# Attention over 64 heads: a loop of three turns written out as straight code

### What is the reference?

```python
x = x + titans_memory(layernorm(x))          # 16 heads of 8, chunks of 128
x = x + experts(layernorm(x))                # 8 experts, the best 2 of each token
x = x + attention(layernorm(x))              # the stage of the change
x = x + relu_ffn(layernorm(x))               # 128 -> 512 -> 128

def attention(x):                            # H = 16, DK = DV = 64, one key and value head
    q = (x @ Wq + bq).reshape(B, S, 16, 64)  # S = 2048
    k = x @ Wk + bk
    v = x @ Wv + bv
    w = softmax(q @ k.T / 8)
    return (w @ v).reshape(B, S, 1024) @ Wo + bo
```

### Which lines change?

The loop on each engine becomes a loop of the language that writes the program, so that `turn` is an integer: the 48 units of the three turns stand one after the other as straight code, and each wait has a constant value. There is no register arithmetic and no jump in the attention. The functions that tell an integer turn from a register (`follow`, `closing`) give the same answers for turns 0 to 2 as before. The loops of the stages ahead of the attention stay.

```diff
--- before.py
+++ after.py
@@ -232,12 +232,12 @@
         NF = FF // P
         ADDS = STEPS - 1
 
-        def attention(engine, head):
+        def attention(head):
 
 
             for c in range(GROUP):
                 head(0, c)
-            with engine.Fori(0, NB - 1) as turn:
+            for turn in range(NB - 1):
                 for c in range(GROUP, GROUP + HEADS):
                     head(turn, c)
             for c in range(GROUP, 2 * GROUP):
@@ -376,7 +376,7 @@
             place_max(0, 0)
             for b in range(2, NB):
                 swap_keys(b, 1)
-            attention(sp, head)
+            attention(head)
             for b in range(NB):
                 sp.wait_ge(fo_added, b + 1 + FREE["fo_added"])
                 sp.dma_start(ov[:, TPB * b:TPB * (b + 1), :], x[:, TPB * b:TPB * (b + 1), :]).then_inc(y_out, 16)
@@ -558,7 +558,7 @@
                 else:
                     sum_probabilities(turn, c, range(1, SUMMED + 1))
 
-            attention(pool, head)
+            attention(head)
             for b in range(NB - 1):
                 add_b2(b)
             rsqrt_rows(4, NB - 1)
@@ -741,7 +741,7 @@
                                      ACT.Copy).then_inc(v_copied, 1)
             act.wait_ge(kl_ready, NB)
             place_max(0, 0, 1)
-            attention(act, head)
+            attention(head)
             save_output(0, ALL - 1)
 
             def relu(n):
@@ -1137,7 +1137,7 @@
             pair_max(0, 1, 2)
             pair_max(0, 1, 3)
             dve.wait_ge(bo_added, 1)
-            attention(dve, head)
+            attention(head)
 
             last_group = ALL // GROUP - 1
 
@@ -1587,7 +1587,7 @@
             pe.wait_ge(ql_ready, 2)
             for i in range(4):
                 max_pair(0, 1, i)
-            attention(pe, head)
+            attention(head)
             last_group = ALL // GROUP - 1
 
             def ffn_up(n):
```

### What did one profiled run look like?

The page is one execution under the profiler, slowest core; times in us unless marked ns, Lnnn a source line. Parts: engine busy times, 40 slices in busy tenths (PEclk is TensorE's granted clock), DMA queues, the critical chain, the costliest instruction groups (busy, mean ns, idle before and its releaser), DMA issues.

```text
span 1712.6 us, 31797 instructions
## 1 busy us (share of the span) xinstructions
PE 1551.2 (91%) x11432; PEld 700.0 (41%) x11432; DVE 1106.5 (65%) x1610; ACT 950.9 (56%) x1149; POOL 1334.2 (78%) x703
## 2 busy tenths in 40 slices
PE   3899998999799999999998899999899998999988
PEld 2798875666223322332332233233223322333336
DVE  6995556556766667666756676676666667677712
ACT  4000103223477676667766776676677676677752
POOL 5894232111499999999999999999899999999991
PEclk8999998999799999999999999999999999999999
DMA  2101110000101121111112111201211121111100
GB/s 79 38 22 29 40 42 10 19 25 6 28 13 13 16 38 18 16 16 38 13 13 43 13 16 17 41 14 13 40 14 16 17 41 15 15 28 24 16 4 25
DMA packets 61099, 40.54 MB, mean 24 GB/s; under 512 B 28720, under 2 KB 56080, under 8 KB 60944
## 3 DMA queue, kind: packets, MB, share of 16 engines
q1 hardware_dynamic: 60512, 38.30, 13.3%
q10 hardware_dynamic: 432, 0.21, 0.1%
HBM read 25.19 MB, written 4.37 MB: 17 GB/s over the span
## 4 chain that ended last, share of the span: by engine, by line
PE 47%; DVE 22%; DMA 19%; issue 6%; ACT 4%; POOL 1%; DVEq 0%; SPq 0%; ACTq 0%; POOLq 0%
PE ps L1448 14%; DMA minus_max<-maxima 11%; DVE cmax L1032 10%; DMA maxima<-m 8%; PE ps L1389 5%; PE ps L1435 4%; PE ps L1311 3%; DVE qlow L1045 3%; ACT ps L679 3%; DVE osum L1053 2%; PE ps L1261 2%; PE ps L1203 2%; PE ps L1482 2%; PE ps L1468 1%; PE ps L1318 1%
## 5 line engine op out<-in xcount | busy, mean ns | idle before, releaser
L529 POOL TENSOR_TENSOR acc<-acc,pr 128x1024 f32<-128x1024 f32 x382 | 909.3, 2380 | 62.2 <-ACT pr L669 27.5
L1032 DVE TENSOR_REDUCE cmax<-ps 128x1 f32<-128x1024 f32 x512 | 626.3, 1224 | 332.4 <-PE ps L1435 328.1
L669 ACT ACTIVATE pr<-ps 128x1024 f32<-128x1024 f32 x512 | 499.2, 1021 | 221.2 <-PE ps L1411 208.8
L1448 PE MATMUL ps<-pr,vt 128*64 128x512 f32 x2048 | 495.9, 604 | 22.8 <-DVE osum L1053 15.4
L679 ACT ACTIVATE ps<-minus_max 128x1024 f32<-128x1024 f16 x256 | 263.1, 1028 | 134.7 <-DMA minus_max<-maxima 127.9
L1389 PE MATMUL ps<-qhh,khl 64*128 64x512 f16 x1024 | 307.4, 378 | 31.4 <-ACT ps L679 25.2
L1389 PE MATMUL ps<-qhh,klh 64*128 64x512 f16 x1024 | 303.2, 378 | 0.0
L1435 PE MATMUL ps<-khh,qhh 64*128 64x512 f16 x1024 | 205.8, 397 | 33.5 <-DVE cmax L1032 33.0
L1448 PEld LDWEIGHTS ps<-pr,vt 128*64 128x64 f32 x2048 | 127.0, 136 | 252.4 <-issue 176.8
L1389 PE MATMUL ps<-qlow,klh 64*128 64x512 f16 x512 | 193.5, 378 | 0.0
L1389 PE MATMUL ps<-qlow,khl 64*128 64x512 f16 x512 | 193.5, 378 | 0.0
(11 more groups left out here) (183 smaller groups left out, 1919.1 us busy)
## 6 DMA issues: line engine op xcount, KB each, us to landing
minus_max<-maxima SPq DMA_DIRECT2D x64, 128.0 KB, 4.3
share<-inverses SPq DMA_DIRECT2D x14, 512.0 KB, 5.9
qhh<-qhh SPq DMA_DIRECT2D x64, 64.0 KB, 1.9
qlow<-qlow SPq DMA_DIRECT2D x64, 64.0 KB, 1.9
scratch<-ukk SPq DMA_DIRECT2D x32, 96.0 KB, 2.0
sub<-scratch SPq DMA_DIRECT2D x64, 48.0 KB, 1.9
ew<-in_ew SPq DMA_DIRECT2D x24, 128.0 KB, 2.2
x<-in_x SPq DMA_DIRECT2D x4, 256.0 KB, 5.1
```

The lines of the kernel that those rows point to most:

```text
L529: nc.gpsimd.tensor_tensor(acc[:, c % 2, :, :], first, pr[:, j, :, :], ALU.add).then_inc(pool_acc, 1)
L669: nc.scalar.activation(pr[:, j, :, :], ps[:, 2 * (j % 2):2 * (j % 2) + 2, :], ACT.Exp).then_inc(p_ready, 1)
L1032: V.tensor_reduce(cmax[:, c % 2, i // 2, i % 2:i % 2 + 1], ps[:, at:at + 2, :].rearrange("p b c -> p (b c)"), AX.X, ALU.max).then_inc(mx_f ...
L1448: last = mm(ps[DK * a:DK * (a + 1), OB, :], vt[:, t, :], pr[:, t // 2, a, :], start=(t < 2), stop=(t >= KT - 2))
```

### What were the times without the change?

| | before |
|---|---|
| time, median of three runs | 1704.1 us |
| profiled execution, its own time / its span | 1714.35 us / 1712.6 us |
| instructions in the profile | 31797 |
| PE busy | 1551.2 us (91%) |
| DVE busy | 1106.5 us (65%) |
| ACT busy | 950.9 us (56%) |
| POOL busy | 1334.2 us (78%) |
| queue q8, instruction | 93 packets, 1.52 MB |
| queue q14, instruction | 62 packets, 0.51 MB |
| POOL L529, 446 adds of 128x1024 | about 2.38 us each |
| POOL L534, 63 folds of 128x512 | 1.274 us each |

### What was expected?

The prediction took GpSimd to set the pace in the attention. Savings of 6.5 us at the two jumps and 2 us of smaller waits, 8.5 us in all, gave 1695.5 us, range 1682 to 1704 us.

### What happened to the run time?

Change in run time: +0.4%.

The straight code is slower: 1707.73 us (median, 1706.74 to 1709.78) against 1701.07 us (1696.74 to 1704.28) for the loop in the same comparison, a ratio of 1.004 with a 95% interval of 1.0027 to 1.0053. In a later comparison it took 1709.5 us beside 1694.2 us of the kernel before, 1.0096 [1.0074, 1.0119].

What follows compares the result with a forecast made beforehand.

Steps and rivals of the forecast that it cites:

- GpSimd is the limit in the attention: In the attention: GpSimd idles 17.6 us in the loop's first turn, less than TensorE's 23.7 us, so its delays delay the end.
- Every computing instruction and every waited-for value stays: In the attention: the change removes only two jumps back and the register arithmetic of the waits.
- The written-out units' 18.6 us each: Eight heads already written out, 148.84 us together, taken as the measure for the turns' excess, some 20 us over three turns.
- 6.5 us of GpSimd's waits at the two jumps: At the loop's two jumps: GpSimd stands 1.85 us at 908 and 2.22 + 2.41 us at 1214, counted as saved.
- 2 us for smaller waits behind slow register work: In the attention loop: smaller waits behind slow register work, counted as 2 us saved.
- Stalls of about 2.35 us at each finished group: On GpSimd, about twice a turn, where a finished group is projected and transposed: six stalls, 14 us, that stay.
- Instruction fetching does not grow: Instruction queues: 2.03 MB over 31797 instructions is 64 bytes each, so the turns are already fetched anew.
- starved fetching: Straight code starves an engine's fetch oftener: six more TensorE pauses of 3.12 us passed whole to GpSimd, about 1714 us.
- the slower side: Whole kernel: the case of a time slower by over 0.5%, chance 0.09.
- the half per cent of no change: Whole kernel: the case of a time within 0.5% of the kernel before, chance 0.41.

### Why was the prediction wrong?

The main cause of the measured slowdown: each chained add of GpSimd (one that adds to the result of the one before) waits for ScalarE's exponential and for GpSimd's own preceding add. The straight code puts the second wait on an instruction of its own ahead of the add, and the gap between two chained adds grows from 79 to 143 ns. GpSimd sets the pace, so the 288 chained adds of the three turns cost 18.4 us. With only the order of those two waits exchanged, the straight code took 1684.7 us, where as changed it takes 1707.7 to 1709.5 us.

- **GpSimd is the limit in the attention, so what delays it delays the end: right.** With GpSimd alone written out, the kernel took 1708.5 us, as slow as with all engines written out; with all others written out and GpSimd looped, it took 1695.8 us; the kernel before took 1695.5 us beside both.
- **Every computing instruction and every waited-for value stays, so only jumps and register arithmetic go: the step that failed.** The values stayed, but the waits moved to other instructions. I took the register arithmetic for a cost that could only go away. It was the carrier of the wait that was already met, and it ran in the shadow of the add before. The trace that I predicted from, of a run of the kernel before of 1714.35 us, already showed this: gaps of 79 ns between chained adds in the loop and of 143 ns in the units that were already written out. The sum held no term for it; it is +18.4 us, where the sum had -8.5 us in all.
- **The written-out units' 18.6 us each as the pace of a unit without loop or group work: wrong, from the same step.** They are no faster than the looped units with their group work in a second traced run of the kernel before, one of 1690.47 us: 297.0 / 16 = 18.56 us. I split the turns' excess over them into group work and jumps, and so did not see that in its gaps the loop is the faster form: the units written out were those with the long gaps.
- **6.5 us of GpSimd's waits at the two jumps: the right kind, too large.** The run of 1690.47 us has 1.50 us at each, 3.0 us in all. They went away in the straight code. The Trainium skill, Runtime: NRT & Kernel Launch, section Instruction fetch mechanics, has a taken branch outside the fetched window stall on a fetch, and names this as a reason to unroll fully. The trace agrees on a pause at each jump, of 1.50 us on GpSimd; that it is a fetch is not shown, and with the waits where they fell the unrolled kernel was the slower one, by 1.004.
- **2 us for smaller waits behind slow register work: wrong.** Without any loop on the four other engines the ratio was 1.0004 [0.9994, 1.0014], and on GpSimd the gap between chained adds is 79 ns with a register's value in the loop and with a constant in the straight code with the two waits exchanged.
- **Stalls of about 2.35 us at each finished group that stay: wrong.** They are no trait of the group work. They belong to an execution of 1714.35 us, in which GpSimd waited 27.9 us for ScalarE; the run of 1690.47 us waited 1.5 us, at a jump, and had none of them at the groups. In that longer execution the row maxima went out to DRAM and came back in 3.2 and 4.3 us (medians), against 2.9 and 4.0 us, and TensorE waited 10.0 us for them instead of 1.4. That this made ScalarE late is likely but was not isolated.
- **Instruction fetching does not grow: right.** The instruction queues' 2.03 MB became 1.74 MB. The strongest way to slower that I named, starved fetching, did not happen; the time ended on the slower side by another way.

Two sums of the prediction are off by 0.1 us, which changes nothing: 1704.1 less 8.5 is 1695.6 us, and the first two turns exceed 16 written-out units by 6.1 and 9.6 us. That the forecast of 1695.5 us is also what the kernel before took in the later comparisons is chance and bears nothing out.

That the first comparison shows 6.7 us and not the 13.8 us by which the turns differ comes from the kernel before: it took 1701.1 us there, and 1694.2 and 1695.5 us in the later ones. The straight code's medians were 1707.7 and 1709.5 us. So it is luck that the first ratio, 1.004, lies within the half per cent of no change to which the prediction gave 0.41; the later 1.0096 is beyond it on the slower side, which had 0.09. Why before was slower in the first comparison stays open; of it there is only the one execution of 1714.35 us to look at.

### What carries over to other kernels?

Where one engine runs a chain of its own instructions back to back, look at which wait each of them carries: the one that is met last, mostly that for its own predecessor, belongs on the instruction itself, and the one that is met early ahead of it. Here the order of two lines was worth 23 to 25 us in straight code, and the same exchange cost 14.4 us with the loops kept. Unrolling the four other engines was worth nothing. For GpSimd the three turns take 888.8 us looped and 888.6 us straight with the better order, though 4.6 us between the medians of those two kernels are not explained. The loop kept, with the waits exchanged in the written-out units alone, was not tried. Compare a unit that is already written out with one in the loop before unrolling the rest, gap against gap and not unit against unit, and look where the profiled execution's own time lies among the timed ones.

### What did the runs show of the hardware that was not expected?

- On GpSimd, a dependent add starts 79 ns after the one before ends if it carries the wait itself, 143 ns if an EVENT_SEMAPHORE ahead of it does, and 159 ns if a register instruction carries it and another follows. The Trainium skill, Perfetto Trace Analysis, section GPSIMD Engine Instruction, describes an instruction as decoded and pushed into a wait queue, where it waits for its semaphores. The 64 ns that an add saves when it carries the last wait itself fit this.
- Waits with values from a register were no slower than constant ones (79 ns in both). At each of the two jumps GpSimd stood 1.50 us, half a per cent of a turn of 297 us.
- Which of two waits goes on the instruction differs between loop and straight code for the same order of the source lines: in the loop the second, in the straight code the first. The two programs were built so.
